# Adjacency counts from sign steps on ScalarE, differenced between neighbours, with the loop's register values loaded ahead

**Trace summary.** How to read it: one execution, slowest core, us unless ns; L and a number is a source line. 1 busy time by engine, 2 the same in 40 slices (tenths; PEclk the granted TensorE clock), 3 DMA queues, 4 the chain that set the end, 5 groups by cost and what they waited for, 6 DMA issues and landing times. The chain is left out here.

```text
span 976.3 us, 14368 instructions
## 1 busy us (share of the span) xinstructions
PE 907.4 (93%) x4781; PEld 698.5 (72%) x4781; DVE 696.6 (71%) x1286; ACT 498.1 (51%) x756; POOL 380.4 (39%) x326
## 2 busy tenths in 40 slices
PE   4998999899999999989999899899999999999970
PEld 3998878778887888768888687566666666666640
DVE  6956889966546677776668867588766677667765
ACT  2665477753634344452635224665566556665530
POOL 2002000065100751016601253677666766667530
PEclk9999999999999999999999989899999999999995
DMA  6433000052101420014200614599999999999778
GB/s 179 140 122 122 28 1 0 1 205 80 51 1 54 130 86 1 1 54 130 71 1 22 210 80 171 173 346 330 330 339 359 345 334 357 343 358 345 263 182 202
DMA packets 57164, 159.77 MB, mean 164 GB/s; under 512 B 13901, under 2 KB 21651, under 8 KB 48656
## 3 DMA queue, kind: packets, MB, share of 16 engines
q1 hardware_dynamic: 44725, 147.50, 44.2%
q0 software_dynamic: 12288, 11.36, 4.2%
q10 hardware_dynamic: 91, 0.13, 0.1%
HBM read 152.71 MB, written 25.58 MB: 183 GB/s over the span
## 5 line engine op out<-in xcount | busy, mean ns | idle before, releaser
L261 PE MATMUL ps<-split_operands 128*125 128x512 f32 (+5 forms) x690 | 268.3, 389 | 13.3 <-DVE split_operands L1334 4.8
L263 PE MATMUL ps<-split_operands 128*125 128x512 f32 (+5 forms) x690 | 261.7, 379 | 0.0
L262 PE MATMUL ps<-split_operands 128*125 128x512 f32 (+5 forms) x690 | 261.6, 379 | 0.0
L667 POOL DMA_INDIRECT yrow_scratch<-work,row_i x64 | 151.3, 2364 | 96.0 <-ACT work L1006 93.5
L261 PEld LDWEIGHTS ps<-split_operands 128*125 128x125 f32 (+3 forms) x690 | 131.0, 190 | 42.5 <-issue 6.4
L263 PEld LDWEIGHTS ps<-split_operands 128*125 128x125 f32 (+3 forms) x690 | 130.6, 189 | 26.6
L262 PEld LDWEIGHTS ps<-split_operands 128*125 128x125 f32 (+3 forms) x690 | 131.3, 190 | 23.7
L1557 DVE TENSOR_TENSOR gate_up_lo<-expert_weights,split_operands 128x2048 fp32r<-128x2048 f32 x64 | 146.2, 2285 | 0.5 <-ACT split_operands L988 0.5
L393 POOL TENSOR_TENSOR split_operands<-work,split_operands 128x512 fp32r<-128x512 f32 x66 | 83.5, 1293 | 153.1 <-ACT split_operands L375 140.8
L988 ACT ACTIVATE split_operands<-expert_weights 128x2048 fp32r<-128x2048 f32 x64 | 121.8, 1903 | 0.0
L2049 PE MATMUL ps<-expert_weights,work 128*117 128x512 f32 x256 | 120.3, 592 | 0.5 <-issue 0.5
(11 more groups left out here) (218 smaller groups left out, 1312.8 us busy)
## 6 DMA issues: line engine op xcount, KB each, us to landing
expert_weights<-experts_in SPq DMA_DIRECT2D x64, 1024.0 KB
expert_weights<-experts_in SPq DMA_DIRECT2D x64, 512.0 KB, 8.9
work<-w_in SPq DMA_DIRECT2D x12, 1024.0 KB, 5.1
yrow_scratch<-work SPq DMA_DIRECT2D x5, 1500.0 KB
split_operands<-yrow_scratch SPq DMA_DIRECT2D x4, 1120.0 KB
work<-cw_in SPq DMA_DIRECT2D x3, 1024.0 KB, 5.1
work<-rows_in SPq DMA_DIRECT2D x10, 256.0 KB, 4.6
work<-wmix_in SPq DMA_DIRECT2D x4, 512.0 KB, 5.4
```

The lines of the kernel that those rows point to most:

```text
L261: pe.matmul(o, a[1], b[0], start=start, stop=False)
L262: pe.matmul(o, a[0], b[1], start=False, stop=False)
L263: return pe.matmul(o, a[0], b[0], start=False, stop=stop)
L667: pool.indirect_dma_start(yrow, bass.IndirectOffsetOnAxis(ap=row_i[:, e:e + 1], axis=0), OS[e % 4], None, bounds_check=last_row, oob_is_er ...
```

**Old kernel.**

- time, median of 3 (lowest to highest): 976.4 us (970.89 to 981.33)
- the profiled execution's own time: 978.12 us
- its span: 976.3 us
- TensorE matmul busy: 907.4 us (93%)
- VectorE busy: 696.6 us (71%)
- ScalarE busy: 498.1 us (51%)
- first counting product starts / last one of the stage starts: 113.21 us / 191.20 us

**Computes.**

```python
m = jax.nn.relu(x[src]) + EPS
z = m * t
zmax = jax.ops.segment_max(z, dst, num_segments=N)
e = jnp.exp(z - zmax[dst])
denom = jax.ops.segment_sum(e, dst, num_segments=N)
alpha = e / (denom[dst] + 1e-16)
agg = jax.ops.segment_sum(alpha * m, dst, num_segments=N)
h = agg + x
h = jax.nn.relu(_ln(h @ w1 + b1, lg, lb))
return h @ w2 + b2
```

**Patch.** ScalarE makes the destination side of every chunk: one Sign pass over `n - 0.5 - dst` gives a step of 126 values, and products of source one-hots with these steps are half-sums over destinations; scaled by one half and subtracted from their right neighbour they are the counts. VectorE makes all five source one-hots of a group and no destination row. The PSUM result is copied to SBUF by ScalarE (`adj_copy`), differenced by VectorE (`adj_difference`), then split; the PSUM banks are free after the copy. The products are 126 columns wide. VectorE and ScalarE load the 14 register values of all tiles before the counting, in the last steps of the attention. The exponentials' first two tiles are multiplied and split before the counting on both engines. TensorE starts the aggregation of the first tiles when their own low parts are there. To make room, the squares of the attention's sketches are done in place in another buffer, with the waits that this needs.

```diff
         gsteps = fg(3960, NT, NG, p=1)
-        srcf, dstf = [fg(4130 + 2 * CH * i, 2 * CH, p=T) for i in range(2)]
+        srcf, dst_neg = [fg(4130 + 2 * CH * i, 2 * CH, p=T) for i in range(2)]
         iota_h = FG[0:T, 4790:4790 + 313].bitcast(F16)
-        apart = FG[0:T, 5104:5104 + 313].bitcast(F16)
-        iota_odd = FG[0:T, 8544:8544 + 126].bitcast(F16).rearrange("p (a n) -> p a n", a=2)
+        steps = FG[0:T, 5104:5104 + 313].bitcast(F16)
         one_hot_src = FG[0:T, 6656:6656 + G * 313].bitcast(BF16).rearrange("p (g n) -> p g n", g=G)
-        one_hot_dst = FG[0:T, 8224:8224 + G * 63].bitcast(BF16).rearrange("p (g n) -> p g n", g=G)
+        step_dst = FG[0:T, 8224:8224 + G * 63].bitcast(BF16).rearrange("p (g n) -> p g n", g=G)
         srci = fg(8544, CH, p=T).bitcast(I32)
         dsti = fg(8712, CH, p=T).bitcast(I32)
-        adj = fg(9216, 2, N, p=T)
+        adj = FG[0:T, cut(9216, 2 * N)].rearrange("p (i s n) -> p i s n", i=2, s=NT)
+        cum = [fg(o, NT, T + 1, p=T) for o in (5418, 10466)]
         zero_b = FG[0:T, 8880:9136].bitcast(BF16)
 
         MRP, KEY = [fg(320 * i, NT, E, p=T) for i in range(2)]
...
@@ -808,15 +812,6 @@
                 act.activation(OT[0][:, :, cut(t * T, T)], ps[:, t % 2, 0:KD * T].rearrange("p (k n) -> p k n", k=KD),
                                ACT.Copy).then_inc(S("xt_hi"), 1)
 
-            def adj_out(j):
-
-                act.wait_ge(S("adj_ps"), j + 1)
-                if j >= 2:
-                    act.wait_ge(S("adj_tr"), j - 1)
-                act.activation(adj[:, j % 2, 0:313], ps[0:T, 2 * (j % 2), 0:313], ACT.Copy)
-                act.activation(adj[:, j % 2, 313:N], ps[0:T, 2 * (j % 2) + 1, 0:312], ACT.Copy).then_inc(S("adj_sb"), 1)
-
-
             def exponential(L, s):
                 n = NT * L + s
...
                 act.activation(EX[0][:, s, :], EE[s % 2], ACT.Copy).then_inc(S("e_hi"), 1)
 
+            def adj_copy(j):
+                act.wait_ge(S("adj_ps"), j + 1)
+                if j >= 2:
+                    act.wait_ge(S("adj_diff"), j - 1)
+                act.activation(cum[j % 2][:, 0:4, :], ps[0:T, 2 * (j % 2), 0:4 * (T + 1)].rearrange("p (s n) -> p s n", s=4),
+                               ACT.Copy, scale=0.5)
+                act.activation(cum[j % 2][:, 4, :], ps[0:T, 2 * (j % 2) + 1, 0:T + 1], ACT.Copy, scale=0.5).then_inc(S("adj_sb"), 1)
+
             def adj_to_hi(j):
-                act.wait_ge(S("adj_ps"), j + 1)
-                b = 2 * (j % 2)
-                act.activation(AT_hi[:, 0:4, cut(j * T, T)], ps[0:T, b, 0:4 * T].rearrange("p (s n) -> p s n", s=4), ACT.Copy)
-                act.activation(AT_hi[:, 4, cut(j * T, T)], ps[0:T, b + 1, 0:T], ACT.Copy).then_inc(S("adj_hi"), 1)
+                act.wait_ge(S("adj_diff"), j + 1)
+                act.activation(AT_hi[:, :, cut(j * T, T)], adj[:, j % 2, :, :], ACT.Copy).then_inc(S("adj_hi"), 1)
 
             act.wait_ge(S("zmax_neg"), 1)
+            act.wait_ge(S("ranges"), 1)
+            tiles = [tile_values(act, j) + (first_chunk(act, j),) for j in range(NT)]
             act.wait_ge(S("attn_ps"), NT)
             for s in range(2):
                 exponential(0, s)
             for s in range(2):
                 exponential_hi(0, s)
-
-            act.wait_ge(S("ranges"), 1)
+            for s in range(2):
+                weighted_hi(0, s)
+
             act.wait_ge(S("vector_consts"), 1)
             act.wait_ge(S("x_rows"), NT)
 
-            def last_of_group(group, lo, first=False):
-
-                if not first:
-                    act.wait_ge(S("last_one_hot"), group)
-                act.activation(apart, iota_h, ACT.Abs, scale=-1.0, bias=srcf[:, bass.ds(lo + G - 1, 1)]).then_inc(S("apart"), 1)
-                act.wait_ge(S("one_hot_free"), group * G + G)
-                act.wait_ge(S("apart"), group + 1)
-                act.activation(one_hot_src[:, G - 1, :], apart, ACT.Relu, scale=-1.0, bias=one_c[:]).then_inc(S("last_one_hot"), 1)
+            def destination_steps(group, lo, j):
+
+                for i in range(G):
+                    act.wait_ge(S("one_hot_free"), group * G + i + 1)
+                    act.activation(step_dst[:, i, :], steps[:, cut(T * j, T + 1)], ACT.Sign,
+                                   bias=dst_neg[:, bass.ds(lo + i, 1)]).then_inc(S("step"), 1)
 
             for j in range(NT):
-                groups, before = tile_values(act, j)
-                lo = act.value_load(lohi_i[0:1, 0, j:j + 1], min_val=0, max_val=CH - 1)
-                last_of_group(before, lo, not j)
+                groups, before, lo = tiles[j]
+                destination_steps(before, lo, j)
                 if j >= 1:
-                    adj_to_hi(j - 1)
+                    adj_copy(j - 1)
+                if j >= 2:
+                    adj_to_hi(j - 2)
                 with act.Fori(1, groups + 1) as q:
-                    last_of_group(before + q, lo + q * G)
-            weighted_hi(0, 0)
+                    destination_steps(before + q, lo + q * G, j)
+            adj_copy(NT - 1)
+            adj_to_hi(NT - 2)
...
                 dve.wait_ge(S("pk_a"), t + 1)
+                if t >= 2:
+                    dve.wait_ge(S("pk_lo"), t - 1)
                 dve.tensor_tensor(by_pair(MT3[t % 2]), phi_k_banks(t)[:, :, 1, :], by_pair(MT[t % 2]), ALU.mult).then_inc(S("pk_ab"), 1)
...
-            dve.memset(dstf[:, CH:2 * CH], -1.0)
+            dve.memset(dst_neg[:, CH:2 * CH], 1.0)
             dve.tensor_copy(srcf[:, 0:CH], srci)
-            v1(dve.tensor_copy(dstf[:, 0:CH], dsti))
+            v1(dve.tensor_scalar(dst_neg[:, 0:CH], dsti, -1.0, None, ALU.mult))
             dve.tensor_copy(iota_h, iota_i)
-            for j in range(2):
-                dve.tensor_copy(iota_odd[:, j, :], iota_i[:, cut(T * (2 * j + 1), T + 1)])
+            dve.tensor_scalar(steps, iota_i, -0.5, None, ALU.add)
             for j in range(1, NT):
-                last = dve.tensor_scalar(member[:, cut((j - 1) * CH, CH)], dstf[:, 0:CH], float(T * j), None, ALU.is_ge)
+                last = dve.tensor_scalar(member[:, cut((j - 1) * CH, CH)], dst_neg[:, 0:CH], float(-T * j), None, ALU.is_le)
...
                     dve.tensor_tensor(OT[1][:, :, cut((t - 1) * T, T)], ps[:, (t - 1) % 2, 0:KD * T].rearrange("p (k n) -> p k n", k=KD),
                                       f(OT[0][:, :, cut((t - 1) * T, T)]), ALU.subtract).then_inc(S("xt_lo"), 1)
-                if t >= 2:
+                if 2 <= t < NT:
                     mix_add(t - 2)
                 if t == 2:
                     zmax_neg(0)
                     tile_ranges()
-
+                    tiles = []
...
 
             def adj_low(j):
                 dve.wait_ge(S("adj_hi"), j + 1)
-                b = 2 * (j % 2)
-                dve.tensor_tensor(AT_lo[:, 0:4, cut(j * T, T)], ps[0:T, b, 0:4 * T].rearrange("p (s n) -> p s n", s=4),
-                                  f(AT_hi[:, 0:4, cut(j * T, T)]), ALU.subtract)
-                dve.tensor_tensor(AT_lo[:, 4, cut(j * T, T)], ps[0:T, b + 1, 0:T],
-                                  f(AT_hi[:, 4, cut(j * T, T)]), ALU.subtract).then_inc(S("adj_lo"), 1)
-
-            def exp_times_message(L, s):
-                n = NT * L + s
-                dve.wait_ge(S("exp"), n + 1)
-                if s >= 2:
-                    dve.wait_ge(S("em_lo"), n - 1)
-                dve.tensor_tensor(EP[s % 2], EE[s % 2], HN[:, s, :], ALU.mult).then_inc(S("em"), 1)
-
-            def weighted_lo(L, s):
-                dve.wait_ge(S("em_hi"), NT * L + s + 1)
-                dve.tensor_tensor(EM[1][:, s, :], EP[s % 2], f(EM[0][:, s, :]), ALU.subtract).then_inc(S("em_lo"), 1)
-
...
             for j in range(NT):
-                near = iota_odd[:, j // 2, :] if j % 2 else iota_h[:, cut(T * j, T + 1)]
-                groups, before = tile_values(dve, j)
-                lo = dve.value_load(lohi_i[0:1, 0, j:j + 1], min_val=0, max_val=CH - 1)
-                one_hots(before, lo, near)
+                groups, before, lo = tiles[j]
+                source_one_hots(before, lo)
                 if not j:
                     mix_add(NT - 1)
                 with dve.Fori(1, groups + 1) as q:
-                    one_hots(before + q, lo + q * G, near)
+                    source_one_hots(before + q, lo + q * G)
                 if j >= 1:
-                    adj_low(j - 1)
-            exp_times_message(0, 0)
-            exponential_lo(0, 0)
-            exp_times_message(0, 1)
-            weighted_lo(0, 0)
-            exponential_lo(0, 1)
-            adj_low(NT - 1)
-            weighted_lo(0, 1)
-
+                    adj_difference(j - 1)
+                if j >= 2:
+                    adj_low(j - 2)
+            adj_difference(NT - 1)
 
             def cw_add(L, t):
...
                         exponential_lo(L, s)
+                    if not L and s >= NT - 1:
+                        adj_low(s - 1)
                 if L:
...
```

(113 more changed lines are left out.)

**Forecast.** VectorE was taken to pace counting, with TensorE the chain behind it. Groups 15 us, turns 2 and wait 2 make 19 us, less 6 for the late start and 1 for slow clock: 12 to 13 gained, 963.5 us, range 956 to 971.

**Outcome.** Faster: a run takes 1.1% less time than it did.

The changed kernel took 963.68 us (median of 4 executions, 959.11 to 969.82), the one before 978.67 us on the same chips (4 executions, 970.89 to 981.33). The ratio on record is 0.9886 with a 95% interval of 0.9838 to 0.9933: about 11 us less, at least 6.5 us and at most 16. It is not the quotient of the two medians, which lie 15.0 us apart, but the interval covers both. The profiled execution took 959.11 us with a span of 957.3 us. TensorE was busy for 888.3 us (93% of the span), VectorE for 682.7 us (71%), ScalarE for 498.0 us (52%).

What follows compares the result with a forecast made beforehand.

Steps and rivals of the forecast that it cites:

- The group's length: Counting loop: a group of five chunks falls from about 1.99 to 1.55 us, 15 us over 35 groups.
- the turns between tiles: Counting stage, change of tile: VectorE stops reading registers but makes a difference per tile, some 2 us less in all.
- Who paces the loop: Counting loop: VectorE's five source rows set the pace at about 1.55 us per group, with ScalarE below at 1.3 us.
- ScalarE's term: Counting loop: five sign passes at 0.26 us each at most, sized from a copy of 125 columns, 1.3 us per group.
- 1.62 us per group at most: Counting loop: upper bound on TensorE's time for a group's products, part of it waiting.
- The wait before the aggregation: Between counting and aggregation: TensorE's wait of 2.33 us mostly goes, about 2 us.
- The late start: Start of counting: first product some 6 us later, from register reads and the exponentials' work ahead of VectorE's first source row.
- Reading registers: Before the first exponential: fourteen register values on ScalarE at 0.37 us each, 5 us.
- The slow clock after the pause: First counting products: after TensorE's pause a slow clock costs about 1 us more.
- Reaching the end: Behind the counting stage: TensorE is the chain, so the 12 to 13 us gain should reach the kernel's end.
- the largest term: Counting loop: the shorter group, about 0.42 us less each, 15 us over 35 groups.
- two mis-sized terms at the start: Before counting: ScalarE's register reads put at 5 us; no gain counted for squaring the attention's sketches in place.

**Why the prediction was right.**

The forecast was 963.5 us with 12 to 13 us gained; the kernel took 963.68 us, at a ratio of 0.9886 (about 11 us), and led by 12.1 us once the first tile was aggregated. That the time itself agrees to 0.2 us is luck: the four executions spread from 959.11 to 969.82 us, and the kernel before came out at 978.67 us, 2.3 us above the figure that the forecast started from. The main cause of the outcome is that a group of five chunks takes 1.55 us instead of 1.99: VectorE no longer makes the destination rows, which cost 0.16 us a piece, and makes a fifth source row instead. With the whole change but the counting itself, the kernel ran at 1.0018 of the time before (0.9985 to 1.0052) and aggregated 14.0 us later than the changed kernel. The parts around the counting cost 2.6 us by the trace, and 14.0 less 2.6 are the 11.4 us by which the aggregation starts earlier.

- **The group's length**, forecast at 1.55 us, was measured at 1.55 us (25 source rows in 7.74 us). The counting stage, from its first product to its closing one, shrank by 15.7 us; the forecast had 15 us for the groups and 2 us for the turns between tiles. From first to closing product the five tiles took 14.4 us less, the four turns 1.35 us less. That the turns gain from the registers read ahead is borne out: with the registers read in the loop again the stage was 2.5 us longer, and with the old counting and the registers ahead it was 76.0 us instead of 78.0.
- **Who paces the loop.** The forecast had VectorE at 1.55 us per group and ScalarE at 1.3 us. ScalarE's term was mis-sized: its sign passes go out every 0.308 us when nothing holds them, 1.54 us per group. The bound of 0.26 us came from a copy out of PSUM of the same width, without a bias; the sign pass takes its bias from memory and lasts 387 ns against that copy's 264. It also reads from SBUF and not from PSUM; which of the two makes it longer was not run. It changed nothing, since VectorE needs 1.55 us anyway, but there was no slack of a quarter of a microsecond. With the sign passes alone cut to 32 columns the stage stayed at 62.3 us, with the source rows alone cut to 376 columns it took 61.7. The Trainium skill, "ScalarE: Activation LUTs", section "What ACT_TABLE_LOAD costs", gives 280 ns plus 0.833 ns per element for an activation with such a bias, and an overlap of about 93 ns: an estimate of 385 ns long and 292 ns apart for 126 elements. The trace agrees, with 387 ns; the spacing in the loop was 308 ns, a little above.
- **TensorE.** The forecast put it at 1.62 us per group at most, which was a safe bound but hid how near it is: with both other engines' passes cut short, and both waiting for it, it took 58 ns per product, and a run of 175 took 10.50 to 10.61 us, about 1.5 us per group. "TensorE: Matmul & The Clock Gate" in the Trainium skill, section "Wait — 56ns, not 53.3ns?", gives the width over 2.4 GHz plus 2.5 ns for products that follow one another directly, an estimate of 55 ns for 126 columns; this trace, with a weight load before every product, shows 58.
- **The wait before the aggregation.** Forecast: about 2 us of 2.33 go. Measured: the aggregation follows the closing product after 0.24 instead of 2.76 us, 2.5 us less. With the old counting and the exponentials ahead it was 0.41 us, so it comes from the order of the work, not from the counting. In the kernel before, the granted clock was 0.82 from 195.5 to 199.5 us, right behind that wait; the lead grows from 11.4 to 12.1 us there.
- **The late start** was forecast at 6 us and measured at 6.9 us, but as the sum of two errors. Reading registers was mis-sized: 0.37 us each was the time that an engine was seen to stand, divided by the reads, where part of the reading was hidden behind its work. On the bare queue ScalarE's 14 took 7.14 us, 0.51 us each, where the forecast had 5. VectorE's 14 stood in the way of the attention's last steps as well (2.27 and 4.39 us), which the forecast left out. With the registers read in the loop the first product started 8.5 us earlier and the aggregation 6.0 us earlier. Against that stood a gain which the forecast missed: squaring in place lets ScalarE scale the next sketch before VectorE has written the low part of the last one, and a step of 1.89 us became 1.17 (over six steps, 12.0 us became 9.5). With the attention's squares written to their own buffer again, counting started 3.7 us later, and the aggregation 1.6 us. So of the 6.9 us the registers are 8.5, the squares 3.7 the other way, and 2.1 are left for the exponentials' work ahead of the counting; these are differences of single executions, which spread by 1.5 us before the kernels differ.
- **The slow clock after the pause**, forecast at about 1 us. TensorE stood for 3.20 us before its first product and ran at a granted clock of 0.57 on average from 120 to 124 us, partly at 1.2 GHz; the first tile took 12.25 us. With the registers read in the loop it stood for 0.90 us and kept the full 2.4 GHz from 108 to 120 us. But the pause alone does not bring the slow clock: with the squares in their own buffer TensorE stood for 3.29 us, the clock was 1.00 from 120 to 128 us, and the first tile took 11.60 us, 0.7 us less; with both makers' passes cut short it stood for 3.29 us too, at 1.00. What decides it is open. Nor was it an extra cost against the kernel before, whose clock was 0.50 from 146 to 149 us. The windows of the changed kernel and of the one with the registers read in the loop, then of the one with the squares in their own buffer:

```profile
116.00:120.00 4.00, 0.89 (x3) 0.22 (x1) 3.96 (x8) 3.12 (x9) 0.00 (x0) 0.91 0.01 2
120.00:124.00 4.00, 3.91 (x40) 3.91 (x41) 3.66 (x12) 2.20 (x6) 0.00 (x0) 0.57 0.01 4
```

```profile
108.00:112.00 4.00, 3.10 (x20) 2.28 (x19) 4.00 (x9) 2.62 (x7) 0.00 (x0) 1.00 0.00 0
112.00:116.00 4.00, 3.48 (x57) 3.23 (x55) 4.00 (x14) 3.12 (x10) 0.00 (x0) 1.00 0.02 4
```

```profile
120.00:124.00 4.00, 0.71 (x7) 0.33 (x5) 4.00 (x9) 2.85 (x8) 0.00 (x0) 1.00 0.01 2
124.00:128.00 4.00, 3.48 (x56) 3.23 (x55) 4.00 (x14) 3.04 (x10) 0.00 (x0) 1.00 0.02 4
```

- **Reaching the end.** The gain was forecast to pass through, because TensorE is the chain behind the stage. It was 12.1 us at the first reciprocal of the convolutions and 12.1 us at the last. The 19.0 us between the ends of the two profiled executions overstate it: 4.8 of them arose where the kernel before alone ran at a lower clock (0.78 from 560 to 580 us).

So the total was right because the largest term was right, and because two mis-sized terms at the start nearly cancelled. Reading the registers ahead does not pay: by the trace it costs 6.0 us of the 17.4 us by which the kernel that reads them in the loop starts the aggregation ahead of the one before (193.96 less 176.59). The timings do not settle it (ratio 0.9851, 0.9793 to 0.9908, against 0.9886).

**What to carry to other kernels.**

Price a loop by each engine's period, and price every engine near the limit from an instruction of its own kind: a loop that is cut for one engine soon meets the next. Here three engines ended within about 0.05 us of each other (1.55, 1.54 and 1.5 us per group), and a shorter pass on one of the two makers alone brought at most 0.6 us of 62.3. Work taken out of a loop's turns has to go somewhere that has slack. The same register reads cost 8.5 us in front of the loop, where the queue has nothing to hide them behind, and 2.5 us in the turns between tiles; that the rows already made cover them there is the likely reason, and was not tested. Before two traces are compared to the microsecond, their granted clocks have to be compared: here about 5 us of the distance between two ends went with the clock.

**What the runs showed that was not expected.**

- Reading one register from SBUF took about 0.5 us of an engine's queue: a load of 0.28 us on ScalarE and 0.30 us on VectorE, an arithmetic step of 0.15 and 0.18 us, and a bounds check of 0.02 us.
- In the second tile of the changed kernel five groups took 8.72 us, 1.74 us each, at a full granted clock, while the other tiles with a full clock took 10.84 to 10.93 us for seven, 1.55 us each. With both engines' passes cut short the second tile again took 8.72 us for five groups, while both of them had time left. With one engine's passes cut short the second tile did the same (8.74 and 8.73 us). With the registers read in the loop, or the squares in their own buffer, no tile did; with the old counting the fourth did (11.20 us for five groups, against 13.6 us for seven in other tiles). It costs about 1 us. Its cause was not found.
- Cutting a pass short took little off it: the sign pass of 32 instead of 126 columns lasted 317 instead of 387 ns, the source row of 376 instead of 626 columns 315 instead of 381 ns.
